# A fourth lane in a fused two-layer decoder with experts: other groups, and pieces moved between VectorE and ScalarE

## What was changed

- A fourth lane with banks 6 and 7, those of the expert blocks, takes one tile (3) through its front alone. Its buffers lie in the space of the weights `w4` and of the ring of expert weights, so `w4` is loaded later, after the rows of the first group.
- The groups are 4, 3, 1 in the first expert step (15, 13 and 9 blocks; before 13, 13 and 11) and 4, 4 in the second (11 and 11; before 12 and 10).
- From DVE to ACT: the rounded copy `hi` of q and k in the three narrow attentions, and the lower part (`low`) of the wide attention's features. From ACT to DVE: the bias of k, in one operation of 128x512 in place of four of 128x128.
- At the start: x comes in two transfers; the merge of LoRA on DVE is a stream of its own beside the lanes, and TensorE waits for each merged part where it first needs it; the masks are made in the same way beside the lanes; the buffer `nm` is cleared once for the first attention and not for every tile.
- Semaphores are shared by other steps of a lane, and `ORDER` is new on each engine.

```diff
-GROUPS3 = ((0, 1, 2), (3, 4, 5), (6, 7))
-GROUPS6 = ((0, 1, 2, 3, 4), (5, 6, 7))
+GROUPS3 = ((0, 1, 2, 3), (4, 5, 6), (7,))
+GROUPS6 = ((0, 1, 2, 3), (4, 5, 6, 7))
 BLOCKS_MAX = 18
...
-LANES = 3
-PATHS = ((("front", 0), ("front", 3), ("front", 6), ("back", 1), ("back", 4), ("back", 7)),
-         (("front", 1), ("front", 4), ("front", 7), ("back", 2), ("back", 5)),
-         (("front", 2), ("front", 5), ("back", 0), ("back", 3), ("back", 6)))
+LANES = 4
+PATHS = ((("front", 0), ("front", 4), ("front", 7), ("back", 2), ("back", 5)),
+         (("front", 1), ("front", 5), ("back", 0), ("back", 3), ("back", 6)),
+         (("front", 2), ("front", 6), ("back", 1), ("back", 4), ("back", 7)),
+         (("front", 3),))
...
+        with ExitStack() as short:
+            short_lane = lane_tensors(LANES - 1, lambda name, shape, dt: short.enter_context(nc.sbuf_tensor(name, shape, dt)))
+        loaded, part = {"w4": sb("in_w4", [128, WIDTH["w4"]])}, {}
+        w_ring = sb("w_ring", [128, WRING, 2 * HID6 + C6])
         for name, parts in LAYOUT.items():
-            loaded[name] = sb(f"in_{name}", [128, WIDTH[name]])
+            if name != "w4":
...
             if s["stage"] is SOFT:
-                e.wait_ge(load["x"], 16)
+                e.wait_ge(load["x" if s["t"] < LANES else "x_late"], 16)
             elif s["stage"] is WIDE:
...
-            for name in ("x", "w1", "ctx", "w2"):
+            early = LANES * D
+            sp.dma_start(loaded["x"][:, 0:early], ins["x"][:, 0:early]).then_inc(load["x"], 16)
+            sp.dma_start(loaded["w1"][:], ins["w1"]).then_inc(load["w1"], 16)
+            sp.dma_start(loaded["x"][:, early:], ins["x"][:, early:]).then_inc(load["x_late"], 16)
+            for name in ("ctx", "w2"):
                 sp.dma_start(loaded[name][:], ins[name]).then_inc(load[name], 16)
             sp.dma_start(mask_in[:], ins["mask"]).then_inc(load["mask"], 16)
...
-            for name in ("w4", "w5"):
-                sp.dma_start(loaded[name][:], ins[name]).then_inc(load[name], 16)
+            sp.dma_start(loaded["w5"][:], ins["w5"]).then_inc(load["w5"], 16)
...
+                if f is F3 and g["k"] == 0:
+                    sp.dma_start(loaded["w4"][:], ins["w4"]).then_inc(load["w4"], 16)
...
         def pool_attention(e, s, t):
+            pool_rstd(e, s)
             if s["first"]:
                 e.wait_ge(s["load"], 16)
-            pool_rstd(e, s)
+            yield
+            e.wait_ge(*at(s, "xn_ready"))
             e.tensor_tensor(s["xb"], X[:, t, :], s["w"]["bo"], ALU.add).then_inc(up(s, "xb_ready"), 1)
-            if s["kind"] == "soft":
+            if s["kind"] == "cross":
                 e.memset(s["nm"], 0.0).then_inc(up(s, "nm_zero"), 1)
             yield
 
         def pool_wide(e, s, t):
             pool_rstd(e, s)
+            yield
+            e.wait_ge(*at(s, "xn_ready"))
             e.memset(s["kv"], 0.0).then_inc(up(s, "kv_zero"), 1)
             e.memset(s["v4"][:, :, HDL:HDL + 1], 1.0).then_inc(up(s, "v_one"), 1)
             yield
...
         def _(e):
+            e.memset(lanes[0]["inv"][:, 0:1], 0.0).then_inc(zeros_ready, 1)
             for lane in lanes:
                 e.memset(lane["v"], 0.0).then_inc(zeros_ready, 1)
-            e.wait_ge(zeros_ready, LANES)
+            for lane in lanes:
+                e.memset(lane["nm"], 0.0).then_inc(zeros_ready, 1)
+            e.wait_ge(zeros_ready, 1 + LANES)
             for lane in lanes:
                 e.memset(lane["v"][:, :, HD:HD + 1], 1.0).then_inc(zeros_ready, 1)
-            e.memset(lanes[0]["inv"][:, 0:1], 0.0).then_inc(zeros_ready, 1)
             e.wait_ge(load["consts"], 16)
-            e.tensor_copy(ident_b[:], ident).then_inc(masks_ready, 1)
-            for g in range(NG):
-                e.tensor_copy(causal_b[:, g, :], const["causal"]).then_inc(masks_ready, 1)
-                e.tensor_copy(causal_tb[:, g, :], const["causal_t"]).then_inc(masks_ready, 1)
 
             def prepare(e):
+                e.tensor_copy(ident_b[:], ident).then_inc(masks_ready, 1)
+                yield
+                for g in range(NG):
+                    e.tensor_copy(causal_b[:, g, :], const["causal"]).then_inc(masks_ready, 1)
+                yield
+                for g in range(NG):
+                    e.tensor_copy(causal_tb[:, g, :], const["causal_t"]).then_inc(masks_ready, 1)
+                yield
                 e.memset(xb_in[:], 0.0).then_inc(prepared, 1)
...
         def split(e, s, a):
 
-            e.tensor_copy(s["hi"][:, a:a + NG, :].bitcast(F32R), s["qk"][:, a:a + NG, :]).then_inc(up(s, "hi_ready"), 1)
-            yield
             e.wait_ge(*at(s, "hi_ready", 1 + a // NG))
             e.scalar_tensor_tensor(s["qks"][:, a:a + NG, :], s["hi"][:, a:a + NG, :], const["k_lo"] if a else const["q_lo"],
                                    s["qk"][:, a:a + NG, :], ALU.mult, ALU.add).then_inc(up(s, "split_ready"), 1)
 
         def dve_attention(e, s, t):
             b0, b1 = s["bank"], s["bank"] + 1
-            soft = s["kind"] == "soft"
+            soft = s["kind"] in ("soft", "cross")
+            yield from dve_norm(e, s, t, s["xn"])
             if s["first"]:
                 e.wait_ge(s["load"], 16)
-            yield from dve_norm(e, s, t, s["xn"])
+                e.wait_ge(zeros_ready, ZEROS)
+            e.wait_ge(*at(s, "k_out"))
+            e.tensor_tensor(s["qk"][:, NG:2 * NG, :], PS[:, b0, :].rearrange("p (g q) -> p g q", g=NG),
+                            s["w"]["bqk"][:, NG:2 * NG].unsqueeze(2).to_broadcast([128, NG, T]), ALU.add).then_inc(up(s, "k_ready"), 1)
+            yield
             e.wait_ge(*at(s, "v_out"))
             e.tensor_tensor(s["v"][:, :, 0:HD], PS[:, b1, 0:D].rearrange("p (h d) -> p h d", h=H),
                             s["w"]["bv"].rearrange("p (h d) -> p h d", h=H), ALU.add).then_inc(up(s, "v_ready"), 1)
...
                     e.wait_ge(*at(s, ready))
-                    yield from split(e, s, a)
+                    split(e, s, a)
                     yield
...
-                    e.wait_ge(*at(s, "feat_ready", 1 + a // NG))
-                    yield from split(e, s, a)
+                for a in (0, NG):
+                    split(e, s, a)
                     yield
...
-            def low(u):
-                e.wait_ge(*at(s, "u_out", u + 1))
-                if u >= 2:
-                    e.wait_ge(*at(s, "feat_ready", u - 1))
-                e.tensor_scalar(s["ex4"][:, u % 2], PS[:, unit_bank(s, u), :], 0.0, None, ALU.min).then_inc(up(s, "low_ready"), 1)
-
...
-            low(0)
-            yield
-            low(1)
-            yield
             feature(0)
             yield
             feature(1)
-            yield
-            low(2)
-            yield
-            low(3)
             yield
             feature(2)
...
         @block.vector
         def _(e):
 
-            e.wait_ge(load["w1"], 16)
-            e.wait_ge(lora_product, 1)
             w = part["w1"]
-            for a in range(2):
-                e.scalar_tensor_tensor(w["wqk"][:, 512 * a:512 * a + 512], PS[:, 4 + a, :], LORA_SCALE,
-                                       w["wqk"][:, 512 * a:512 * a + 512], ALU.mult, ALU.add).then_inc(lora_merged, 1)
-            e.scalar_tensor_tensor(w["wv"], PS[:, 6, 0:D], LORA_SCALE, w["wv"], ALU.mult, ALU.add).then_inc(lora_merged, 1)
-            e.scalar_tensor_tensor(w["wo"], PS[:, 7, 0:D], LORA_SCALE, w["wo"], ALU.mult, ALU.add).then_inc(lora_merged, 1)
-            e.wait_ge(zeros_ready, ZEROS)
-            e.wait_ge(load["consts"], 16)
 
             def prepare(e):
 
+                e.wait_ge(load["w1"], 16)
+                e.wait_ge(lora_product, 1)
+                for a in range(2):
+                    e.scalar_tensor_tensor(w["wqk"][:, 512 * a:512 * a + 512], PS[:, 6 + a, :], LORA_SCALE,
+                                           w["wqk"][:, 512 * a:512 * a + 512], ALU.mult, ALU.add).then_inc(lora_merged, 1)
+                    yield
+                e.scalar_tensor_tensor(w["wv"], PS[:, 5, 0:D], LORA_SCALE, w["wv"], ALU.mult, ALU.add).then_inc(lora_merged, 1)
+                e.scalar_tensor_tensor(w["wo"], PS[:, 5, D:2 * D], LORA_SCALE, w["wo"], ALU.mult, ALU.add).then_inc(lora_merged, 1)
+                yield
+                e.wait_ge(load["consts"], 16)
...
+        def act_hi(e, s, a):
+
+            e.activation(s["hi"][:, a:a + NG, :].bitcast(F32R), s["qk"][:, a:a + NG, :], ACT.Copy).then_inc(up(s, "hi_ready"), 1)
+
         def act_attention(e, s, t):
             b0, b1 = s["bank"], s["bank"] + 1
-            soft = s["kind"] == "soft"
+            soft = s["kind"] in ("soft", "cross")
+            yield from act_xT(e, s, b0)
             if s["first"]:
                 e.wait_ge(s["load"], 16)
-            yield from act_xT(e, s, b0)
-            for out_key, ready, a, bank in (("q_out", "q_ready", 0, b1), ("k_out", "k_ready", NG, b0)):
-                e.wait_ge(*at(s, out_key))
```

(112 more changed lines are left out.)

56 lines of the change are left out of this document (25 added, 31 removed).

## What the kernel has to compute

```python
x = x + _L0_attn_ref(_layernorm(x))          # causal softmax attention, 16 heads of 8, with LoRA
x = x + _L0_xattn_ref(_layernorm(x), ctx)    # linear attention with elu+1, cumulative over time
x = x + _L0_ffn_ref(_layernorm(x))           # top-2 of 8 experts, 128 -> 256 -> 128, silu
x = x + _L1_attn_ref(_layernorm(x))          # linear attention, 16 heads of 64, gated ("wide")
x = x + _L1_xattn_ref(_layernorm(x), ctx)    # masked softmax attention on ctx, 16 heads of 8
x = x + _L1_ffn_ref(_layernorm(x))           # top-1 of 8 experts, 128 -> 512 -> 128, relu
```

## The kernel as it stood

| | us |
|---|---|
| median of 3 runs | 584.91 (578.64 to 586.2) |
| the profiled execution, its own time | 585.97 |
| its span | 584.0 |
| PE busy (x3976) | 486.2, 83% |
| PEld busy | 382.6, 66% |
| DVE busy (x1114) | 369.6, 63% |
| ACT busy (x678) | 234.0, 40% |
| POOL busy (x236) | 126.2, 22% |
| mean granted TensorE clock | 0.875 |

### One profiled run, no edit

One profiled execution on the slowest core, in us unless ns is written; L12 is line 12 of the kernel. 1 busy time (PEld: TensorE's weight loads), 2 busy tenths in 40 slices (PEclk: granted clock), 3 DMA queues, 4 the chain that ended last, 5 costly groups with the idle time before them and its releaser, 6 DMA issues.

```text
span 584.0 us, 10963 instructions
## 1 busy us (share of the span) xinstructions
PE 486.2 (83%) x3976; PEld 382.6 (66%) x4004; DVE 369.6 (63%) x1114; ACT 234.0 (40%) x678; POOL 126.2 (22%) x236
## 2 busy tenths in 40 slices
PE   3898678897998869879999799999789999984582
PEld 1766656665886747577697468886564898762572
DVE  2851795667686646959767788767388845726220
ACT  1414622335442342535544455553336355450131
POOL 5100111242011061321002431020343020054201
PEclk9957856678887996989999899999889999995897
DMA  8930000023133210232231032321101534312661
GB/s 286 355 127 1 2 1 1 1 69 100 38 96 121 68 38 4 71 99 90 79 103 55 28 105 81 97 93 35 29 1 31 161 118 123 123 51 64 207 204 46
DMA packets 36229, 49.70 MB, mean 85 GB/s; under 512 B 3504, under 2 KB 26800, under 8 KB 36048
## 3 DMA queue, kind: packets, MB, share of 16 engines
q1 hardware_dynamic: 34384, 45.33, 24.6%
q0 software_dynamic: 1792, 3.67, 2.1%
HBM read 39.16 MB, written 9.83 MB: 84 GB/s over the span
## 4 chain that ended last, share of the span: by engine, by line
PE 50%; DVE 21%; DMA 10%; POOL 7%; issue 6%; ACT 4%; SPq 1%; POOLq 0%; DVEq 0%; ACTq 0%
PE PS L1271 5%; PE PS L1390 4%; PE PS L1141 4%; PE PS L1145 3%; PE PS L1167 3%; PE PS L1323 3%; PE PS L1387 3%; DVE lane_qks L571 3%; PE PS L1307 2%; POOL y_in L516 2%; PE PS L1211 2%; DMA y_in<-f_ys,f_slot 2%; PE PS L1162 2%; DVE lane_xn L563 2%; PE PS L1279 2%
## 5 line engine op out<-in xcount | busy, mean ns | idle before, releaser
L465 POOL TENSOR_TENSOR lane_ve<-lane_mv,lane_eps 128x1 f32<-128x1 f32 x48 | 11.2, 233 | 328.8 <-DVE lane_mv L559 328.7
L980 ACT ACTIVATE lane_qk<-PS,in_w 128x128 f32<-128x128 f32 x192 | 54.3, 377 | 31.3 <-PE PS L1141 24.7
L596 DVE TENSOR_REDUCE lane_mx<-PS 128x4 f32<-128x512 f32 x64 | 42.0, 684 | 16.0 <-PE PS L1167 15.8
L987 ACT ACTIVATE lane_p<-PS 128x512 f32<-128x512 f32 x64 | 35.4, 597 | 36.2 <-PE PS L1186 36.0
L1390 PE MATMUL PS<-in_w,lane_xT 128*128 128x512 f32 x96 | 46.8, 606 | 3.0 <-DVE lane_p L875 2.7
L1271 PE MATMUL PS<-xbT,w_ring 128*128 128x128 f32 x296 | 44.1, 296 | 1.2 <-ACT xbT L1011 0.8
L1271 PEld LDWEIGHTS PS<-xbT,w_ring 128*128 128x128 f32 x296 | 39.3, 206 | 3.8 <-issue 3.1
L516 POOL DMA_INDIRECT y_in<-f_ys,f_slot x24 | 23.1, 960 | 76.9 <-DMA f_ys<-y_out_sb 71.2
L571 DVE SCALAR_TENSOR_TENSOR lane_qks<-lane_hi_v,in_consts,lane_qk 128x512 fp32r<-128x512 f32 x48 | 35.7, 743 | 0.6
L968 ACT ACTIVATE lane_xT<-PS 128x128 f32<-128x128 f32 x48 | 13.3, 280 | 54.5 <-PE PS L1125 54.4
L1211 PE MATMUL PS<-lane_p,lane_v 128*32 128x128 f32 x768 | 33.6, 330 | 1.8 <-ACT lane_p L987 1.4
(11 more groups left out here) (195 smaller groups left out, 1145.0 us busy)
## 6 DMA issues: line engine op xcount, KB each, us to landing
w_ring<-in_w_dram SPq DMA_DIRECT2D x37, 384.0 KB, 3.0
w_ring<-in_w_dram SPq DMA_DIRECT2D x18, 514.0 KB, 3.6
f_ys<-y_out_sb SPq DMA_DIRECT2D x59, 64.0 KB, 1.5
in_w<-in_w_dram SPq DMA_DIRECT2D x1, 3072.0 KB, 13.7
lane_p<-in_w_dram SPq DMA_DIRECT2D x4, 514.0 KB, 5.4
f_xs<-xb_in SPq DMA_DIRECT2D x2, 832.0 KB, 8.7
xb_in<-f_xs SPq DMA_DIRECT2D x5, 320.0 KB, 6.0
in_w<-in_w_dram SPq DMA_DIRECT2D x2, 772.0 KB, 10.9
```

Of the source, the lines that this page charges most:

```text
L596: e.tensor_reduce(s["mx"][:, i, :], PS[:, (b1, b0)[i % 2], :].rearrange("p (g k) -> p g k", g=NG), AX.X, ALU.max).then_inc(up(s, "max_read ...
L980: last = e.activation(s["qk"][:, a + g, :], PS[:, bank, g * T:(g + 1) * T], ACT.Identity, bias=s["w"]["bqk"][:, a + g:a + g + 1])
L987: e.activation(s["p"][:, i].rearrange("p g q -> p (g q)"), PS[:, (b1, b0)[i % 2], :], ACT.Exp, scale=float(HD) ** -0.5).then_inc(up(s, "p_ ...
```

## Timing with the edit

The edit saved 4.5% of the run time.

The changed kernel takes 556.95 us (median of 4 runs, 553.45 to 561.38). The kernel before took 585.56 us on the same chip (578.64 to 586.63). The ratio is 0.9546 with a 95% interval of 0.9486 to 0.9605: 4.5% faster, 28.6 us by the medians.

What follows compares the result with a forecast made beforehand. The prediction took TensorE, fed by chains of waits, as the bound where the change acts. Its terms, 8 + 8 + 4 - 6 = 14 us, plus 2 us from the clock, gave 569 us, with a range of 552 to 590 us.

Steps and rivals of the forecast that it cites:

- 14 us of TensorE's idle time: Whole kernel: sum of 8 (fourth lane), 8 (VectorE's relief) and 4 (start), less 6 (end).
- The clock, forecast at 2 us: Middle of the kernel: denser work might be given a better granted clock, 2 us more gain.
- only idle time can be won: Whole kernel: matmuls and number of blocks (37 and 22) stay the same, so gain can come only from idle time.
- The fourth lane's 8 us: In 40 to 120 us: other work for PE while three chains wait wins about half of 15 us idle.
- VectorE's relief: DVE: 20.2 and 22.1 us go, 16.6 come, 26 us less; a third, 8 us, counted from PE's idle time.
- ScalarE's load: ACT: loses 96 operations, 36 us, gains 80 wide ones, 48 us; 12 us more, with room for it.
- The start, 4 us: Before the first projections at 14.7 us: norm and transpose ahead of the merge save about 4 us.
- The end, 6 us longer: From the last router on: one tile more to scatter and gather, 11 blocks for 10, cost about 6 us.
- The rival, an empty stretch of 25 us behind the first group: Tile 3 holds banks 6 and 7, expert blocks start later, lanes empty; about 600 us; slower by over 2%: 0.13.

## Review

### Why the direction was right and the gain nearly twice the forecast

**The main cause.** In the kernel before, GpSimd ran its copy with bias and its clearings right beside VectorE's xn operation, and this stretched xn from 345 to 803 ns in the median, at the head of every attention of a lane. The change makes GpSimd wait for xn. That wait alone made the kernel before 11.5 us faster (575.2 us, ratio 0.9767); with it taken out of the changed kernel, 19.8 of the 28.6 us of gain were gone (576.7 us; by the ratios 18 of 27). It is the largest single part of the outcome that the runs isolate. The forecast had no term for it and did not speak of GpSimd at all. The trace before had the sign: xn took 713 ns in the mean for 128x128 elements (the page's line L563), while the same operation of the router step (into xn_all), beside which that step gives GpSimd nothing to do, had a median of 346 ns.

That 557 us lies inside the forecast's range of 552 to 590 us is therefore in part luck: with GpSimd's pieces beside xn the changed kernel took 576.7 us, 8 us above the forecast 569, and the gain that the forecast did reckon with, 14 us of TensorE's idle time and 2 us of clock, came out as 6.2 us of idle time and 24.6 us of shorter matmuls.

The Trainium skill, "GPSIMD Engine Reference", section "Specifications", says that GpSimd's SBUF interfaces are shared with VectorE and that instructions of VectorE in a 2-port mode or with two SBUF inputs contend with it. The trace agrees in that xn beside a clearing of 0.95 us took 1.03 us, and without one 0.32; in which mode xn ran, no run here shows. That xn's own length costs the time, and not a longer wait for GpSimd, is read from the waits (13.6 and 12.7 us for rs, with and without the overlap). A kernel that leaves GpSimd's order as it was and only takes away the overlap was not tried.

**What the other parts did.** With three lanes, the wait and a part of the new start together took 573.8 us, so the fourth lane, the groups, the moves with their order and the rest of the start made the last 16.9 us to 557.0. With the wait and the start undone in the changed kernel, 5.5 us of the gain were left by the medians (580.3 against 585.8 us), and 10.4 us between the fastest runs. Whether these parts are worth more where xn is short is not shown. Which of the lane, the groups and the moves it is stays open: both runs that had the moves alone, or all but the moves, needed a newly fitted order and came out at 597.4 and 626.3 us. The single clearing of nm for the first attention stayed in every run on the changed kernel and has no price of its own.

**The clock, forecast at 2 us, was mis-sized most.** The forecast held that with the same matmuls only idle time can be won, and this failed: TensorE's idle time fell by 6.2 us only. PE's busy time fell from 486.2 to 461.6 us with the same matmuls, 24.6 of the 30.8 us of span. The granted clock rose from 0.875 to 0.920, which takes 57 us out of the time at 1.2 GHz (146 to 89 us). With GpSimd's overlap back, it fell to 0.892, and 15.5 of 22.5 us came back as busy time of the matmuls. So it seems that what is saved in the chains of a lane is paid a second time by the clock. The Trainium skill, "TensorE: Matmul & The Clock Gate", section "What's actually happening", calls the throttled state the default, which activity releases; the profiles agree in that the clock rose in the first 340 us from 0.83 to 0.91 while 8% more matmuls were made in them. That density is the cause is not shown: useless matmuls of 10.8 us put into the first 120 us went with a clock of 0.76 for 0.72 between 20 and 140 us and cost 3 us by the ratio (1 to 5 us), so that they gained nothing.

**The fourth lane's 8 us, from half of the idle time in 40 to 120 us, is the step that failed in its mechanism.** PE's idle time there stayed at 14.9 us (15.0 before). The lane did bring more work into the stretch, 618 matmuls for 538, but as faster matmuls at a clock of 0.78 for 0.67 and not as filled gaps. That these came with the lane and its groups and order is borne out by the other runs: the changed kernel with GpSimd's pieces beside xn ran 611 there, and the three-lane kernels with GpSimd's wait 552 and, with all moves too, 538.

**VectorE's relief, 26 us less, was right as a sum of the moved rows** (42.3 us went, 16.3 came), and counting a third of it as gain was a guess that no run confirms. **ScalarE's load was mis-counted:** the forecast took 36 us off it by 96 operations times the mean of 0.377 us, but it lost 27.0 us. These operations overlap; 192 of them had a busy time of 54.3 us, 0.283 each. With the 47.8 us of new work, forecast at 48, ScalarE got about 20 us more and not 12. Its busy share rose from 40% to 46%; whether the longer work delayed a chain, no run tells.

**The start, 4 us,** moved the first projections by 3.3 us, from 14.74 to 11.47 us. Undone in the changed kernel, it cost 7 us at the end by the ratios and 13.7 by the medians, which the spread of the runs leaves unsure. With three lanes only a part of it was tried.

**The end, 6 us longer, was not.** From the last router's xn to the end the kernel before took 53.3 us and the changed one 53.8. The fourth tile's scatter and gather and the eleventh block fitted into waits for transfers. The scatters and gathers from the end of the ranking on took GpSimd 6.6 us before and take 9.1 now, but the gather of biases behind them, 6.50 us before, takes 3.94. The chain of waits of the kernel before:

```profile
543.45 6.50 DMA y_in<-in_b_dram,f_expert
```

and of the changed kernel:

```profile
515.12 3.94 DMA y_in<-in_b_dram,f_expert
...
541.14 1.54 DMA f_ys<-y_out_sb
```

**The rival, an empty stretch of 25 us behind the first group, did not come.** With four tiles and 15 blocks the first scatter started at 130.2 us for 122.9 and the first gather at 214.0 for 209.3, 4.7 us later, with a tile more done. TensorE was busy for 80.4 of the 100 us from 120 to 220 us, for 83.9 before, at a clock of 0.96 for 0.84, and ran 789 matmuls for 710.

### What to carry to other kernels

Before work on an engine is called free because the engine is 22% busy, look at what runs at the same moment: an operation whose mean is twice that of its twin in another place may be held by it. Here it paid to put GpSimd's copies and clearings after VectorE's short operation at the head of a chain, not beside it. Where the granted clock is well below 1, price a saving by the matmuls done in a stretch, not by idle time, since the gain can appear as shorter matmuls, which here were 24.6 us of 30.8. And undo parts of a large change in both directions, from before and from after: GpSimd's wait gave 11.5 us alone and 19.8 us among the others. Look in the trace, too, whether a run holds the part that it is meant to hold: the new start put into the old kernel left the merge ahead of the first xn.

### What the runs showed of the hardware

A clearing by GpSimd holds VectorE just as long when it is long. In the changed kernel's timeline, the first mask operation on 128x128 elements fell beside the clearing of the block buffer:

```profile
13.34 2.01 POOL L567 MEMSET xb_in<- 128x2304 f32 x1
13.35 2.09 DVE L968 TENSOR_SCALAR mask_b<-mask_in 128x128 bf16<-128x128 int32 x1
```

It took 2.09 us, where later ones of the same form took 0.22. And one unchanged program on one core had granted clocks from 0.884 to 0.915, and its time ran from 578.6 down to 564.2 us with them.
